# Second group's maxima and exponentials among the first group's rounds, z products and logits in other places

**Profile.** The page is one execution under the profiler, slowest core; times in us unless marked ns, Lnnn a source line. Parts: engine busy times, 40 slices in busy tenths (PEclk is TensorE's granted clock), DMA queues, the critical chain, the costliest instruction groups (busy, mean ns, idle before and its releaser), DMA issues.

```text
span 1321.3 us, 11934 instructions
## 1 busy us (share of the span) xinstructions
PE 874.5 (66%) x3816; PEld 540.1 (41%) x3816; DVE 963.2 (73%) x2089; ACT 638.8 (48%) x728; POOL 39.9 (3%) x57
## 2 busy tenths in 40 slices
PE   3689767929995899953316556578331665655898
PEld 1233455415442344440105536566210543655853
DVE  7899986085677666658979699891897969988420
ACT  5500111035855665616386668633639676852610
POOL 0000000004700000000000000000000000000000
PEclk9999988968997899976557767799755777778899
DMA  8765000083013110310000000000000000121601
GB/s 320 316 229 207 27 0 33 0 358 151 1 64 127 63 80 32 127 63 0 0 0 1 1 1 1 1 1 5 0 0 1 0 1 1 64 70 59 253 34 32
DMA packets 18831, 90.08 MB, mean 68 GB/s; under 512 B 2544, under 2 KB 7888, under 8 KB 8400
## 3 DMA queue, kind: packets, MB, share of 16 engines
q1 hardware_dynamic: 18768, 89.34, 17.6%
HBM read 71.51 MB, written 17.83 MB: 68 GB/s over the span
## 4 chain that ended last, share of the span: by engine, by line
DVE 45%; PE 26%; ACT 16%; issue 5%; DVEq 4%; DMA 3%; SPq 0%; ACTq 0%
DVE matrix_parts L1461 5%; ACT matrix_parts L563 4%; ACT matrix_parts L565 4%; PE ps L879 4%; PE ps L1060 4%; DVE matrix_parts L1367 4%; PE ps L688 3%; DVE matrix_parts L1629 3%; DVE s L1216 3%; PE ps L943 3%; PE ps L933 2%; DVE matrix_parts L1556 2%; DVE matrix_parts L1573 2%; DVE matrix_parts L1220 2%; DVE arena L1167 2%
## 5 line engine op out<-in xcount | busy, mean ns | idle before, releaser
L914 PE MATMUL ps<-s 64*128 64x512 f32 x256 | 98.2, 910 | 170.2 <-ACT matrix_parts L536 134.7
L914 PEld LDWEIGHTS ps<-s 64*128 64x128 f32 x256 | 33.2, 277 | 221.4 <-ACT matrix_parts L536 152.5
L422 ACT ACTIVATE arena<-ps 128x512 f32<-128x512 f32 (+3 forms) x24 | 22.6, 952 | 191.2 <-PE ps L729 91.4
L563 ACT ACTIVATE matrix_parts<-matrix_parts 128x2048 f16<-128x2048 f32 x50 | 99.8, 1997 | 28.1 <-DVE matrix_parts L1420 17.8
L1367 DVE TENSOR_REDUCE matrix_parts<-ps 128x1 f32<-128x2048 f32 x32 | 73.0, 2288 | 50.1 <-PE ps L914 49.7
L536 ACT ACTIVATE matrix_parts<-ps,matrix_parts 128x2048 f32<-128x2048 f32 x26 | 51.1, 1964 | 118.5 <-DVE matrix_parts L1367 118.2
L933 PE MATMUL ps<-ident,matrix_parts 128*128 128x128 f32 x416 | 67.3, 330 | 58.6 <-DVE matrix_parts L1629 24.6
L688 PE MATMUL ps<-matrix_parts,s 128*128 (+1 forms) x372 | 86.8, 391 | 19.2 <-DVE matrix_parts L1220 14.3
L565 ACT ACTIVATE matrix_parts<-matrix_parts 128x2048 f16<-128x2048 f32 x50 | 99.4, 1988 | 0.0
L943 PE MATMUL ps<-pb,matrix_parts 128*128 128x128 f32 x512 | 76.3, 320 | 25.4 <-ACT matrix_parts L545 25.4
L943 PE MATMUL ps<-pa,matrix_parts 128*128 128x128 f32 x512 | 75.7, 319 | 25.2 <-ACT matrix_parts L545 25.2
(11 more groups left out here) (318 smaller groups left out, 1702.0 us busy)
## 6 DMA issues: line engine op xcount, KB each, us to landing
arena<-in_adj SPq DMA_DIRECT2D x26, 1024.0 KB, 4.8
matrix_parts<-in_adjT SPq DMA_DIRECT2D x16, 1024.0 KB, 7.2
matrix_parts<-layer_weights SPq DMA_DIRECT2D x16, 1024.0 KB, 4.8
layer_weights<-arena SPq DMA_DIRECT2D x11, 1024.0 KB, 3.9
layer_weights<-zb SPq DMA_DIRECT2D x5, 1024.0 KB, 3.9
zb<-in_adj SPq DMA_DIRECT2D x3, 1024.0 KB, 7.8
s<-in_adj SPq DMA_DIRECT2D x3, 1024.0 KB, 9.1
arena<-in_W SPq DMA_DIRECT2D x1, 1024.0 KB, 4.8
```

What stands on the lines that cost most here:

```text
L563: nc.scalar.activation(unread_relu, e, ACT.Relu, scale=-1.0, bias=t, accum_out=act_relu[:, u:u + 1]).then_inc(sg("act_sums"), 1)
L914: mm = nc.tensor.matmul(ps[:, o:o + CH], qT[rows, (g * GRP + u) * P:(g * GRP + u + 1) * P], kT[rows, c * CH:(c + 1) * CH], start=True, sto ...
```

**Starting point.**

| what | value |
|---|---|
| time, median of 3 | 1318.34 us |
| profiled execution, its own time | 1323.58 us |
| span of its trace | 1321.3 us |
| DVE busy | 963.2 us (73%) |
| PE busy | 874.5 us (66%) |
| ACT busy | 638.8 us (48%) |
| DVE's share of the chain that ended last | 45% |
| granted clock of PE, mean | 0.828 |

**Task.**

```python
h = relu(layernorm(x))
R = (S + I) / rowsum(S + I)
Z, Xf, Xa = 0, h, h
for n in range(2):
    q, k = Xa @ W1.T @ W2.T, Xa @ W3.T
    probs = softmax(q @ k.T)            # 2048 x 2048
    A = probs * top_p_mask(probs, 0.9)  # largest of each row, to 0.9 of its sum
    A = A / A.sum(-1)
    Xf, Xa = R @ Xf, A @ Xa
    Z = Z + Xf @ U1[n].T + Xa @ U2[n].T
x = x + layernorm(h + Z) * g + b
```

**Modification.** The last tile of raw5 is put in `tail` instead of `zb`. PE makes logits (0,1) to (0,3) and (1,0) before the z product, in both steps, and logits (g+2, 0) before the last turn and mix of group g-1. DVE takes the maxima of (1,0) after the first `begin`, (1,1) in the first evaluation, (1,2) and (1,3) in the rounds, adds the z product in the last round, and begins the second group before the low parts of the first. ACT follows with the exponentials. Group 2 is turned in both halves of PSUM, and PE and ACT handle its turns one tile ahead of its mixes.

```diff
--- before.py
+++ after.py
@@ -140,7 +140,7 @@
 
         ahead = {"raw3": (range(0, 6), (arena[:, 0:N], rawT), tail),
                  "raw4": (range(6, 11), (tail, flat(zb)), arena[:, 0:N]),
-                 "raw5": (range(11, NB), (flat(zb), tail), rawT)}
+                 "raw5": (range(11, NB), (tail, flat(zb)), rawT)}
         slots = [att[:, i * N:(i + 1) * N] for i in range(2 * GRP)] + [xfT, rawT]
 
         def e_at(st, g, u):
@@ -199,7 +199,7 @@
 
         def turned_half(st, g, u):
 
-            return 0 if st == 0 and g == NG - 1 and u % 2 else N
+            return 0 if u % 2 and (g == NG - 2 or st == 0 and g == NG - 1) else N
 
         def mixed_at(st, g, u):
 
@@ -434,11 +434,11 @@
                         if n - 2 in tiles:
                             act.wait_ge(*stored(n - 2))
                         elif name == "raw5" and n == first:
-                            act.wait_ge(*stored(ahead["raw4"][0][-2]))
+                            act.wait_ge(*stored(ahead["raw4"][0][-1]))
                         elif n == 1:
                             act.wait_ge(sg("y"), NB)
                         elif name == "raw5" and n == first + 1:
-                            act.wait_ge(*stored(ahead["raw4"][0][-1]))
+                            act.wait_ge(*stored(ahead["raw4"][0][-2]))
                         nc.scalar.activation(buf, dist[:, n, :], ACT.Ln, bias=r_min[:, 0:1]).then_inc(sg("ln_r"), 1)
                         act.wait_ge(sg("ln_r"), n + 1)
                         nc.scalar.activation(buf, buf, ACT.Exp, scale=-1.0).then_inc(sg("inverse"), 1)
@@ -580,13 +580,13 @@
                 for g in range(NG):
                     follows, next_too = g + 1 < NG, g + 2 < NG
                     if g == 0:
-                        for u in range(HEAD, GRP):
-                            evaluate_early(0, 0, u)
+                        evaluate_early(0, 0, 2)
                         exps(1, 0)
+                        evaluate_early(0, 0, 3)
+                        exps(1, 1)
                         evaluate(0, 1)
-                        exps(1, 1)
+                        exps(1, 2)
                         evaluate(0, 2)
-                        exps(1, 2)
                         exps(1, 3)
                         for u in range(GRP):
                             evaluate_early(1, 0, u)
@@ -597,38 +597,39 @@
                         exps(2, 1)
                         evaluate_early(1, 1, 3)
                         continue
+                    if not follows:
+                        turned(g - 1, 0)
+                        evaluate(g, EVALS - 1)
+                        for u in range(GRP):
+                            if u + 1 < GRP:
+                                turned(g - 1, u + 1)
+                            mixed(g - 1, u)
+                        continue
                     turned(g - 1, 0)
-                    if follows:
-                        exps(g + 1, 2)
+                    exps(g + 1, 2)
                     evaluate(g, EVALS - 1)
                     mixed(g - 1, 0)
                     turned(g - 1, 1)
-                    if follows:
-                        exps(g + 1, 3)
-                        evaluate_early(g + 1, 0, 0)
+                    exps(g + 1, 3)
+                    evaluate_early(g + 1, 0, 0)
                     mixed(g - 1, 1)
-                    if follows:
-                        evaluate_early(g + 1, 0, 1)
+                    evaluate_early(g + 1, 0, 1)
                     turned(g - 1, 2)
-                    if follows:
-                        evaluate_early(g + 1, 0, 2)
-                        evaluate_early(g + 1, 0, 3)
+                    evaluate_early(g + 1, 0, 2)
+                    evaluate_early(g + 1, 0, 3)
                     mixed(g - 1, 2)
                     turned(g - 1, 3)
-                    if follows:
-                        evaluate_early(g + 1, 1, 0)
+                    evaluate_early(g + 1, 1, 0)
                     if next_too:
                         exps(g + 2, 0)
-                    if follows:
-                        evaluate_early(g + 1, 1, 1)
+                    evaluate_early(g + 1, 1, 1)
                     mixed(g - 1, 3)
-                    if follows:
-                        evaluate_early(g + 1, 1, 2)
+                    evaluate_early(g + 1, 1, 2)
                     if next_too:
                         exps(g + 2, 1)
-                    if follows:
-                        evaluate_early(g + 1, 1, 3)
+                    evaluate_early(g + 1, 1, 3)
                 if st == 0:
+                    act.wait_ge(*stored(NB - 1))
                     copy(tail[:, 0:DONE], ps[:, 0:DONE], "x_first")
                     copy(qT[:, 0:DONE], ps[:, N:N + DONE], "q_first")
                     copy(kT[:, 0:DONE], ps[:, 0:DONE], "k_first")
@@ -924,8 +925,10 @@
                     if st and g == NG - 1:
                         if u:
                             pe.wait_ge(sg("at_out"), n)
-                    elif g == NG - 1 and u >= 2:
+                    elif g >= NG - 2 and u >= 2:
                         pe.wait_ge(sg("xa_out"), n - 1)
+                    elif g == NG - 2 and u == 1:
+                        pe.wait_ge(sg("e_ready"), NB * (st + 1))
                     elif n and turned_half(st, g, u):
                         pe.wait_ge(sg("xa_out"), n)
                     for j in range(NB):
@@ -949,36 +952,39 @@
                 logits(0, 0)
                 if st == 0:
                     pe.wait_ge(sg("z_xf1"), 1)
-                    for b in range(NB):
-                        o = ps[:, N + b * P:N + (b + 1) * P]
+                for u in range(1, GRP):
+                    logits(0, u)
+                logits(1, 0)
+                pe.wait_ge(sg("e_ready"), NB * st + GRP)
+                for b in range(NB):
+                    o = ps[:, N + b * P:N + (b + 1) * P]
+                    if st:
+                        mm = nc.tensor.matmul(o, tail[:, b * P:(b + 1) * P], u2T[:, 0, :], start=True, stop=True)
+                    else:
                         nc.tensor.matmul(o, xa2T[:, b * P:(b + 1) * P], u1T[:, 1, :], start=True, stop=False)
                         mm = nc.tensor.matmul(o, xfT[:, b * P:(b + 1) * P], u1T[:, 1, :], start=False, stop=True)
-                    mm.then_inc(sg("zxf2"), 1)
-                    pe.wait_ge(sg("z_xf2"), 1)
+                mm.then_inc(sg("zxa1" if st else "zxf2"), 1)
                 for u in range(1, GRP):
-                    logits(0, u)
-                if st:
-                    pe.wait_ge(sg("e_ready"), NB * st + GRP)
-                    for b in range(NB):
-                        mm = nc.tensor.matmul(ps[:, N + b * P:N + (b + 1) * P], tail[:, b * P:(b + 1) * P],
-                                              u2T[:, 0, :], start=True, stop=True)
-                    mm.then_inc(sg("zxa1"), 1)
-                for u in range(GRP):
                     logits(1, u)
                 for u in range(2):
                     logits(2, u)
                 for g in range(1, NG):
                     turn_a(g - 1, 0)
-                    if g + 1 < NG:
-                        logits(g + 1, 2)
+                    if g == NG - 1:
+                        for u in range(GRP):
+                            if u + 1 < GRP:
+                                turn_a(g - 1, u + 1)
+                            mix_a(g - 1, u)
+                        continue
+                    logits(g + 1, 2)
                     mix_a(g - 1, 0)
-                    if g + 1 < NG:
-                        logits(g + 1, 3)
+                    logits(g + 1, 3)
                     for u in range(1, GRP):
+                        if u == GRP - 1 and g + 2 < NG:
+                            logits(g + 2, 0)
                         turn_a(g - 1, u)
                         mix_a(g - 1, u)
                     if g + 2 < NG:
-                        logits(g + 2, 0)
                         logits(g + 2, 1)
 
                 def projections(b0, cols, q0, k0, name):
@@ -1349,7 +1355,6 @@
                                 ALU.mult).then_inc(sg("xf1"), 1)
             make_weights("raw5")
             dve.wait_ge(sg("zxf1"), 1)
-            dve.wait_ge(*stored(NB - 1))
             dve.wait_ge(*stored(NB - 2))
             tell(v.tensor_tensor(zb[:, :, :], pa[:, :, :], high4, ALU.add), "z_xf1")
 
@@ -1469,7 +1474,7 @@
                     e = e_at(st, 0, u)
                     v.scalar_tensor_tensor(out=unread[HEAD + u], in0=e, scalar=cand_f[0][:, u:u + 1], in1=e,
                                            op0=ALU.is_le, op1=ALU.is_gt, accum_out=part[:, u:u + 1])
-                row_max(st, 1, 0)
+                row_max(st, 1, 1)
                 dve.drain()
                 v.tensor_scalar(part[:, 0:HEAD], part[:, 0:HEAD], 2.0, 1e-3, ALU.mult, ALU.add)
                 dve.drain()
@@ -1539,14 +1544,19 @@
                 zs = zsum[:, third(st, g), :]
```

(17 more changed lines are left out.)

**Predicted.** DVE was taken to set the pace in both attention steps, so only its waits and late start pay. Step one 23.6 us plus step two 13.0, less 3, gives 33.6; 1318.3 - 33.6 is 1285 us, range 1277 to 1297.

**After the run.** Faster: a run takes 2.5% less time than it did.

The changed kernel takes 1287.01 us (median of four runs, 1280.91 to 1291.20) against 1319.57 us before (four runs): ratio 0.9745, 95% interval 0.9695 to 0.9796, or about 33 us less. The prediction said 1285 us in a range of 1277 to 1297. The profiled execution took 1284.17 us, with a span of 1282.0 us against 1321.3 us before: the traces lie 39.3 us apart, 6.7 us more than the medians, since the trace before is of a run 4.0 us slower than its median and the trace after of one 2.8 us quicker. The four runs of the changed kernel fall in two pairs: 1284.17 and 1280.91 us at a granted clock of 0.844 and 0.843 over the whole run, 1291.20 and 1289.85 us at 0.830 and 0.832.

The account below looks back on a forecast made before the run.

Parts of the forecast that it names:

- The start of the first step: First step, first group's begin: from 605.1 to about 589, 16 us earlier, without the store's DMA wait and z product ahead.
- What is given back in the rounds: First step's rounds: two z passes cost 4.6 us, the new first maximum up to 3 us; step two also up to 3.
- The early begin of the second group: First group's end, both steps: ScalarE's eight early passes end before DVE asks for them, saving 6.1 us per step.
- The logits of the last group's first tile: Second group, both steps: no longer behind the fourth turn and mix, so waits of 8.60 and 8.88 us go.
- The third group in both PSUM halves: Third group: its turns in both halves lie beside DVE's path and are worth about nothing.
- The 3 us taken off for new small waits: Whole kernel: 3 us subtracted from the summed gains of both steps for new small waits, giving 33.6 us.
- The sum: Both steps: 23.6 us in step one and 13.0 in step two, less 3 for small waits, gives 33.6 us.
- a microsecond or two might be left to ScalarE in the second group: Second group: ScalarE then has nearly as much to do as DVE, so a microsecond or two may remain.
- The way to the other side: Second and third group: PE and ScalarE end last, start's gain is waited away, about 1325 us; chance of slower 0.01.

**Why the prediction was right, and which steps of it were not.**

The main cause of the 33 us: work that DVE (VectorE, the engine that sets the pace) had to wait for was issued earlier, at four places, and DVE's waits fell while its busy time stayed the same (963.2 and 962.9 us). In the traces its waits on logits fell from 49.7 to 34.9 us, those on the last sums of ScalarE (ACT) from 12.2 to 0, on the z product from 6.2 to 0 and on the store from 4.0 to 0. Each of these pieces was undone or done alone; not tried alone were the other order in the second step (z product behind the logits) and the earlier maxima and exponentials of the second group:

- **The start of the first step.** The forecast was that the first group's begin would come 16 us earlier, once the z product no longer stood ahead of the logits and the first sum into Z no longer waited for a store. It came 19.0 us earlier (605.13 to 586.11 us). 4.0 are the store's wait, 13.5 the new order (30.55 to 17.03 us from sum to begin), and 1.5 were there already ahead of the changed code. The mechanism was right; the step was under-sized by about 1.5 us, as logits of up to 3.79 us were reckoned for every tile. Only the first tile's behind the sum took 3.70 us, at a granted clock of 0.51 from 572 to 575 us; the next two took 1.99 us each at 1.00. With the z product put back alone the kernel took 1298.06 us, 0.0074 more in ratio (10 us), and the trace showed 9.1 us more.
- **What is given back in the rounds.** Forecast: 4.6 us for the two passes of the z sum and up to 3 us for a maximum that waits for its logits. Measured: 4.65 us, and waits of 2.82 us in the first and 2.32 us in the second step.
- **The early begin of the second group.** Forecast: 6.1 us in each step, since ScalarE's eight early passes end before DVE asks. With the begin put back alone the wait of 6.10 us returned in each step, and the kernel took 1302.41 us, 0.0102 more in ratio (13 us). By the code the earlier maxima and exponentials are what allows it, and they alone do not remove the wait, since they stayed early in that kernel.
- **The logits of the last group's first tile.** Forecast: 8.60 and 8.88 us. By the traces this is the largest piece. Done alone on the kernel before it took 17.5 us out of the two stretches from the first group's masks to the second's and 15 us off the time (1308.49 against 1322.94 us); undone alone it cost 0.0117 in ratio (15 us, 1303.51 us).
- **The third group in both PSUM halves** was forecast to be worth nothing. Put back in one half, the kernel took 1288.43 us with a ratio of 0.9744 against 0.9745. With two halves PE (TensorE) ends the projections 10 us sooner against DVE's masks of the fourth group, but must then wait for the mask.
- **The 3 us taken off for new small waits** are the term whose reason failed. DVE has no new wait on another engine from the second group's masks to the fourth's; these stretches are 0.75 us longer in the two steps together. What was given back lies elsewhere, in the passage from the first step to the second, which the prediction did not look at: 34.44 us after, 32.74 before. There DVE waits for PE, whose first 32 transposes behind the fourth group's first mask took 5.89 us instead of 4.04, after 10.94 us of idle time instead of 1.62. These 1.85 us are the size of the 1.70 by which the passage grew. The 1.70 and the 0.75 come close to the allowance of 3 by luck.
- **The sum.** Without the allowance the forecast was 36.6 us. The traces show 37.3 at the same places: 3.96 for the store and 13.52 for the order at the start, less 1.42 in the first group, 8.65 in the second; in the second step 4.11 and 8.50. The other 2.0 of the 39.3 us between the traces are 1.5 ahead of the changed code, 1.3 at the start of the second step and 1.6 behind the fourth group's masks, less the 2.45 given back, and such amounts come and go between kernels that have this code alike (the start of the second step took 13.11 to 15.68 us). The medians lie only 33 us apart, and the changed kernel's runs spread from 1280.91 to 1291.20 us, so that 1285 us came within 2 us of the median is in part luck. That a microsecond or two might be left to ScalarE in the second group did not come either: DVE waits for nothing there.

The way to the other side, that PE and ScalarE would end last in the second and third group, did not come: in the first step DVE goes from the first group's masks to the second's in 66.05 us (74.70 before) and from there to the fourth's in 116.93 us (116.48 before).

The Trainium skill, page "Perfetto Trace Analysis", section "Optimization Strategy", advises to find the gaps of the engine that is most contended in a regime, see which semaphore ends them, and make that dependency start sooner. The trace agrees here: the gaps of 6.1 and 8.6 us came off their stretches by their size, that of 4.0 us came off the start in the trace alone, and the piece that closed none of DVE's gaps gave nothing.

What stays open: the 4.0 us of the store are seen as a wait and are too small for the times (1289.29 us with it, 1287.01 without, in different sets of runs). Why unchanged code ahead of the first sum ends up to 5 us apart was not tried, nor what the other order of the second step is worth alone.

**What to carry to other kernels.**

Find the engine that runs almost without a gap through a stage, list its waits, and ask for each which instruction in another engine's written order stands needlessly ahead of the one that ends it; a wait of 8.6 us was ended by moving one call past 16 transposes and 16 products, and it came off its stretch in full, in both steps, done alone as with the other pieces (8.66 and 8.86 us alone, 8.65 and 8.50 with them), though done alone some 2 of these 17.5 us were given back further on. A product that only feeds a running sum can stand behind the logits that feed the busy engine, though the passes that use it still cost their time. An earlier finish of an engine that must wait for the busy one anyway gives nothing (1288.43 against 1287.01 us, ratios 0.9744 and 0.9745).

**What the runs showed of the hardware.**

PE's clock changed the size of the same wait. A turn of 16 transposes took 3.65 us at a granted clock of 0.50 (1.2 GHz) and 1.94 us at 1.00 (2.4 GHz), after idle times of 2.96 and 3.01 us ahead of it, so the idle just ahead does not tell which it will be. These are the last turn of the first group in the kernel before and in the changed one with the last group's first logits put back behind it. The wait behind it was 8.60 us in one kernel and 6.72 us in the other, and a gain read from such a wait carries this error of nearly 2 us.

PE's clock was lower after it had finished early. With the third group turned in two halves it idled 10.94 us ahead of the fourth group's masks, the granted clock was 0.50 from 858 to 862 us, and its next 32 transposes took 5.89 us; with one half it was at work until 1.59 us ahead of them, the granted clock was 1.00 and they took 3.68 us. So it was in all eight kernels: the five with two halves idled 9.72 to 10.94 us and took 5.11 to 6.47 us, the three with one half idled 1.59 to 1.62 us and took 3.68 to 4.04 us. The Trainium skill, page "TensorE: Matmul & The Clock Gate", section "What's actually happening", says that a gate lets only a part of the pulses through, set by how busy PE has been of late. These rows agree with it. The turn started 0.9 us sooner against the mask (2.62 against 3.54 us) and lasted 2.2 us longer, which goes with a passage to the second step of 34.44 us against 33.65 us.
